# Attention by pairs of units, with one PSUM bank per chunk for context, sums and inverses

**Profiler page.** How to read it: one execution, slowest core, us unless ns; L and a number is a source line. 1 busy time by engine, 2 the same in 40 slices (tenths; PEclk the granted TensorE clock), 3 DMA queues, 4 the chain that set the end, 5 groups by cost and what they waited for, 6 DMA issues and landing times.

```text
span 1341.6 us, 20495 instructions
## 1 busy us (share of the span) xinstructions
PE 1257.7 (94%) x6448; PEld 819.6 (61%) x6448; DVE 1031.1 (77%) x1250; ACT 771.3 (57%) x976; POOL 644.8 (48%) x550
## 2 busy tenths in 40 slices
PE   5979999999999999999999999999877899999997
PEld 4745555555555555555555555554445788888886
DVE  7739797887978889788897888978988865455455
ACT  4465666767667676676756757666753544242333
POOL 2446555757657685575766668565551420000000
PEclk9989999999999999999999999999888999999998
DMA  4683341514315143251432505225111210000000
GB/s 159 232 269 88 87 93 42 135 35 99 85 48 133 29 104 78 55 133 22 112 72 61 133 16 118 65 62 118 41 55 36 83 36 17 0 0 16 0 16 16
DMA packets 56517, 100.67 MB, mean 75 GB/s; under 512 B 25449, under 2 KB 31977, under 8 KB 56073
## 3 DMA queue, kind: packets, MB, share of 16 engines
q1 hardware_dynamic: 56475, 100.14, 29.3%
HBM read 34.89 MB, written 14.81 MB: 37 GB/s over the span
## 4 chain that ended last, share of the span: by engine, by line
PE 70%; DVE 18%; issue 6%; SPq 2%; DMA 1%; ACT 1%; DVEq 0%; POOL 0%; ACTq 0%
PE PS L456 24%; PE PS L587 17%; PE PS L568 10%; PE PS L569 8%; PE PS L715 6%; PE PS L604 4%; DVE ts L1171 3%; DVE EO L1170 2%; DVE EO L1223 1%; DVE sum L1254 1%; DVE stats L1124 1%; SPq L365 1%; DVE EO L1178 1%; DVE yacc L1281 1%; DVE ST L1186 1%
## 5 line engine op out<-in xcount | busy, mean ns | idle before, releaser
L870 ACT ACTIVATE PR<-PS 128x1024 f32<-128x1024 f32 (+1 forms) x320 | 300.1, 938 | 240.6 <-PE PS L569 104.7
L587 PE MATMUL PS<-PR,VS 128*64 128x512 f32 (+3 forms) x1536 | 322.1, 512 | 1.7 <-ACT CX L884 1.7
L890 ACT ACTIVATE PR<-PR 128x1024 f32<-128x1024 f32 (+1 forms) x320 | 311.0, 972 | 0.0
L568 PE MATMUL PS<-QSa,KKa 128*128 128x512 f32 (+3 forms) x768 | 284.2, 378 | 8.4 <-ACT PR L870 6.9
L1223 DVE RECIPROCAL EO<-PS 128x512 f32<-128x512 f32 x64 | 214.5, 3351 | 90.7 <-PE PS L604 70.7
L1030 POOL TENSOR_SCALAR_AFFINE_SELECT PR<-PR 128x256 f32<-128x256 f32 x256 | 157.3, 636 | 258.5 <-ACT PR L890 258.5
L569 PE MATMUL PS<-QSb,KKb 68*128 68x512 f32 (+3 forms) x768 | 256.7, 350 | 0.0
L568 PEld LDWEIGHTS PS<-QSa,KKa 128*128 128x128 f32 x768 | 147.2, 192 | 166.3 <-ACT PR L870 92.3
L456 PE MATMUL PS<-XTh,WF 128*128 (+1 forms) x528 | 178.9, 400 | 2.1 <-DVE yacc L1434 1.8
L1039 POOL TENSOR_TENSOR sumf<-sumf,PR 128x1024 f32<-128x1024 f32 x64 | 157.0, 2453 | 10.6 <-POOL sumf L1039 8.6
L569 PEld LDWEIGHTS PS<-QSb,KKb 68*128 68x128 f32 x768 | 147.8, 192 | 10.0
(11 more groups left out here) (134 smaller groups left out, 2064.9 us busy)
## 6 DMA issues: line engine op xcount, KB each, us to landing
QSa<-ST SPq DMA_DIRECT2D x256, 128.0 KB, 2.4
QSb<-ST SPq DMA_DIRECT2D x128, 128.0 KB, 2.5
KKa<-ks_scratch SPq DMA_DIRECT2D x64, 128.0 KB
WFr<-in_wf SPq DMA_DIRECT2D x17, 384.0 KB, 3.0
ks_scratch<-ST SPq DMA_DIRECT2D x6, 1024.0 KB, 4.2
v_scratch<-V SPq DMA_DIRECT2D x2, 2048.0 KB, 8.0
KKb<-ks_scratch SPq DMA_DIRECT2D x32, 128.0 KB
VS<-v_scratch SPq DMA_DIRECT2D x16, 256.0 KB, 3.3
```

The source lines that it names most:

```text
L568: pe.matmul(dst, KKa[b][:, keys], QSa[:, 2 * p + hh, q], start=True, stop=False)
L587: mm = pe.matmul(CTX[DH * hh:DH * (hh + 1), s0 % CH:s0 % CH + w], VS[b][:, t, :], PR[:, u % NP, col:col + w], start=v in CHUNK_START, stop ...
L870: act.activation(PR[:, u % NP, 0:w], SC[:, u % 2, 0:w], ACT.Tanh, scale=1.0 / (CAP * DH ** 0.5)).then_inc(tanh_done, 1)
L890: act.activation(PR[:, u % NP, 0:w], PR[:, u % NP, 0:w], ACT.Exp, scale=CAP).then_inc(exp_done, 1)
```

**Timings so far.**

- Median of 3 runs: 1341.96 us
- Profiled execution: 1343.3 us, span 1341.6 us
- TensorE matmul busy: 1257.7 us (94%)
- TensorE weight load busy: 819.6 us (61%)
- VectorE busy: 1031.1 us (77%)
- ScalarE busy: 771.3 us (57%)
- GpSimd busy: 644.8 us (48%)
- Chain that ended last: PE 70%, DVE 18%, issue 6%
- L1223 reciprocal, 128x512: 64 times, 3351 ns each
- L1271 output addition, 128x1024: 60 times, 1192 ns each
- L1432 multiplication with a PSUM operand, mostly 128x512: 68 times, 690 ns each

**Reference program.**

```python
x = x + layernorm(attention(layernorm(x)))
x = x + layernorm(moe(layernorm(x)))
# attention: 32 query heads of 64 on 8 key/value groups
q, k = rope(h @ Wq), rope(h @ Wk); v = h @ Wv
scores = (q @ k.T + alibi) / 8
scores = 30 * tanh(scores / 30); scores = where(causal, scores, -inf)
attention = softmax(scores) @ v @ Wo + bo
# moe: softmax router, the two best of 8 experts (SiLU, 176 wide), plus a gated shared expert (704 wide)
```

**Patch.** TensorE issues the scores of two units, then the row sums that fall there, then the values of both units, then their side work; it starts three units ahead. Context, row sums and inverses of a chunk share one PSUM bank, one bank for each of the two chunks, and a chunk's row sums wait until its context is copied. The reciprocal of 128x512 sums (64 equal rows for each head) becomes a transpose of 32x32 blocks, a reciprocal of 16 columns, and a transpose back of that broadcast. The split buffers CTh and CTl are doubled, one for each chunk; the second diagonal accumulator is dropped, and VectorE's order around the rotations changes.

```diff
@@ -64,7 +64,7 @@
     return (diagonal(0) + [both(t, CH, CH, 0, CH) for t in range(4)] + diagonal(1))[u]
 
 
-AHEAD = 4
+AHEAD = 3
 NP = 5
 PU = 10
 NU = 2 * PU
@@ -127,7 +127,7 @@
         PS = ctx.enter_context(nc.psum_tensor("PS", [P, 8, CH], F32))
         SC = PS[:, 0:4, :].rearrange("p (b k) n -> p b (k n)", b=2)
         PV = PS[:, 4:6, :]
-        CTX, SUM = PS[:, 4, :], PS[:, 5, :]
+        CTX = SUM = [PS[:, 4 + c, :] for c in range(2)]
         SD = PS[:, 6:8, :]
 
 
...
@@ -581,10 +582,10 @@
                     pe.wait_ge(exp_done, NU * n + u + 1)
                 if v in CHUNK_START:
                     m = 4 * n + 2 * p + CHUNK_START[v]
-                    if not isinstance(m, int) or m >= 1:
-                        pe.wait_ge(ctx_read, m)
+                    if not isinstance(m, int) or m >= 2:
+                        pe.wait_ge(split_done, m - 1)
                 for hh, t, s0, w, col in unit_pieces(v):
-                    mm = pe.matmul(CTX[DH * hh:DH * (hh + 1), s0 % CH:s0 % CH + w], VS[b][:, t, :],
+                    mm = pe.matmul(CTX[s0 // CH][DH * hh:DH * (hh + 1), s0 % CH:s0 % CH + w], VS[b][:, t, :],
                                    PR[:, u % NP, col:col + w], start=v in CHUNK_START, stop=v in CHUNK_END,
                                    skip_group_check=True)
                 mm.then_inc(pv_done, 1)
@@ -597,15 +598,14 @@
                     pe.wait_ge(pool_summed, POOL_SUMS * (2 * n + p) + SUMMED[2])
                 else:
                     pe.wait_ge(dve_summed, DVE_SUMS * (2 * n + p + 1))
-                if not isinstance(m, int) or m >= 1:
-                    pe.wait_ge(sums_read, m)
-                acc = (sum0, sum1)[c]
+                pe.wait_ge(ctx_read, m + 1)
+                acc = (sum0, sumf)[c]
                 for hh in range(2):
-                    mm = pe.matmul(SUM[DH * hh:DH * (hh + 1), :], ones[:], acc[:, hh, :], start=True, stop=True,
+                    mm = pe.matmul(SUM[c][DH * hh:DH * (hh + 1), :], ones[:], acc[:, hh, :], start=True, stop=True,
                                    skip_group_check=True)
                 mm.then_inc(sums_done, 1)
 
-            def project_out(m, p, projections, halves=(0, 1)):
+            def project_out(m, p, c, projections, halves=(0, 1)):
 
                 pe.wait_ge(split_done, m + 1)
                 pe.wait_ge(proj_read, projections)
@@ -615,9 +615,17 @@
                     if halves[0] == 1 and half == 0:
                         pe.wait_ge(lg_read, 1)
                     for k in (2 * half, 2 * half + 1):
-                        mm = three(SD[:, half, D * (k % 2):D * (k % 2 + 1)], lambda _: CTh[:, k, :],
-                                   lambda _: CTl[:, k, :], lambda _: WOh[:, p, :], lambda _: WOl[:, p, :], [0])
+                        mm = three(SD[:, half, D * (k % 2):D * (k % 2 + 1)], lambda _: CTh[c][:, k, :],
+                                   lambda _: CTl[c][:, k, :], lambda _: WOh[:, p, :], lambda _: WOl[:, p, :], [0])
                 mm.then_inc(y_done, 1)
+
+            def chunk_sums(n, g, b, u, first, last):
+
+                p, v = divmod(u, PU)
+                if v == 0 and not (first and b == 0 and p == 0) and not (last and b == B - 1 and p == 1):
+                    row_sums(n - (p == 0), 1 - p, 1)
+                if v == 4:
+                    row_sums(n, p, 0)
 
             def side(n, g, b, u, first, last):
 
@@ -628,16 +636,12 @@
                 more = not (last and b == B - 1)
                 hoisted = not more and p == 1
                 projections = NPROJ + 2 * n + 2 + (2 if more and p == 1 else 0)
-                if v == 0 and before and not hoisted:
-                    row_sums(n - (p == 0), 1 - p, 1)
                 if v == 1 and before:
                     if b == 0 and p == 1:
                         pe.wait_ge(wo_ready, g + 1)
-                    project_out(m - 2, 1 - p, projections)
-                if v == 3:
-                    row_sums(n, p, 0)
-                if v == (3 if hoisted else 4) and before:
-                    project_out(m - 1, 1 - p, projections)
+                    project_out(m - 2, 1 - p, 0, projections)
+                if v == (3 if hoisted else 6 if p == 1 else 4) and before:
+                    project_out(m - 1, 1 - p, 1, projections)
                 if more and p == 0 and v in (6, 8):
                     if b == B - 1 and v == 6:
                         pe.wait_ge(wq_ready, g + 2)
@@ -657,20 +661,24 @@
                 if v == 9 and not more:
                     row_sums(n, p, 1)
                 if v == 9 and hoisted:
-                    project_out(m, p, projections, (1, 0))
+                    project_out(m, p, 0, projections, (1, 0))
 
             def body(g, first=False, last=False):
                 for b in range(B):
                     n = 2 * g + b
-                    for u in range(NU):
-                        if u + AHEAD < NU:
-                            scores(n, g, b, u + AHEAD)
-                        elif b == 0:
-                            scores(n + 1, g, 1, u + AHEAD - NU)
-                        elif not last:
-                            scores(n + 1, g + 1, 0, u + AHEAD - NU)
-                        context(n, g, b, u)
-                        side(n, g, b, u, first, last)
+                    for u in range(0, NU, 2):
+                        for ahead in (u + AHEAD, u + AHEAD + 1):
+                            if ahead < NU:
+                                scores(n, g, b, ahead)
+                            elif b == 0:
+                                scores(n + 1, g, 1, ahead - NU)
+                            elif not last:
+                                scores(n + 1, g + 1, 0, ahead - NU)
+                        chunk_sums(n, g, b, u, first, last)
+                        for i in range(2):
+                            context(n, g, b, u + i)
+                        for i in range(2):
+                            side(n, g, b, u + i, first, last)
 
             pe.wait_ge(ones_ready, 1)
             for u in range(AHEAD):
...
@@ -872,7 +880,7 @@
 
 
 
-            CONTEXT_COPIED = {1: -1, 4: 0, 11: 1, 14: 2}
+            CONTEXT_COPIED = {1: -1, 5: 0, 11: 1, 15: 2}
 
             def context_copied(n, c):
                 m = 4 * n + c
@@ -881,7 +889,7 @@
                     act.wait_ge(split_done, m - 1)
                 else:
                     act.wait_ge(ks1_stored, 16)
-                act.copy(CX[:, c % 2, :], CTX).then_inc(ctx_read, 1)
+                act.copy(CX[:, c % 2, :], CTX[c % 2]).then_inc(ctx_read, 1)
 
             def exponential(n, u):
 
@@ -1038,18 +1046,20 @@
                     wait_apart(pool, pool_summed, done + k, pool_passed)
                 pool.tensor_tensor(out, a, b, ALU.add).then_inc(pool_summed, 1)
 
-            def first_chunk_sums(n, p):
+            def first_chunk_sums(n, p, part):
                 u, m, done = PU * p, 4 * n + 2 * p, POOL_SUMS * (2 * n + p)
-                wait_apart(pool, mask_done, masked_count(n, u + 2), pool_passed)
-                if not isinstance(m, int) or m >= 2:
-                    wait_apart(pool, sums_done, m - 1, pool_passed)
+                wait_apart(pool, mask_done, masked_count(n, u + 1 + part), pool_passed)
+                if part == 0:
+                    if not isinstance(m, int) or m >= 2:
+                        wait_apart(pool, sums_done, m - 1, pool_passed)
+                    else:
+                        pool.wait_ge(v_stored[1], 16)
+                    pool.tensor_copy(sum0[:, :, 0:P], by_head(u, 0, P)).then_inc(pool_summed, 1)
+                    summed_add(None, done, sum0[:, :, P:CH], by_head(u, P, CH), by_head(u + 1, 0, CH - P))
                 else:
-                    pool.wait_ge(v_stored[1], 16)
-                pool.tensor_copy(sum0[:, :, 0:P], by_head(u, 0, P)).then_inc(pool_summed, 1)
-                summed_add(None, done, sum0[:, :, P:CH], by_head(u, P, CH), by_head(u + 1, 0, CH - P))
-                summed_add(2, done, sum0[:, :, 3 * P:CH], sum0[:, :, 3 * P:CH], by_head(u + 1, 3 * P, CH))
-                summed_add(3, done, sum0[:, :, 2 * P:CH], sum0[:, :, 2 * P:CH],
-                           PR[:, (u + 2) % NP, 0:CH].rearrange("p (h s) -> p h s", h=2))
+                    summed_add(2, done, sum0[:, :, 3 * P:CH], sum0[:, :, 3 * P:CH], by_head(u + 1, 3 * P, CH))
+                    summed_add(3, done, sum0[:, :, 2 * P:CH], sum0[:, :, 2 * P:CH],
+                               PR[:, (u + 2) % NP, 0:CH].rearrange("p (h s) -> p h s", h=2))
 
             def full_sums(n, u):
 
@@ -1059,7 +1069,7 @@
                 wait_apart(pool, exp_done, NU * n + u + 1, pool_passed)
                 if v == 4:
                     if not isinstance(n, int) or n >= 1 or p == 1:
-                        wait_apart(pool, dve_summed, DVE_SUMS * (2 * n + p - 1) + SUMMED[7], pool_passed)
+                        wait_apart(pool, sums_done, 4 * n + 2 * p, pool_passed)
```

(103 more changed lines are left out.)

**After the run.** New time over old: 1.0538, so slower.

The change makes the kernel slower: 1413.71 us (median of 4 runs, 1411.83 to 1416.66) against 1342.26 us before (median of 4 runs), a ratio of 1.0538 with an interval of 1.0519 to 1.0557. The profiled execution took 1416.66 us, its span is 1414.9 us. Before the change the granted clock is 1.00 in every stretch of 50 us between 140 and 890 us; at the ends of the attention it goes down to 0.89, lower than the 0.95 given above.

A forecast was written before the change was run, and what follows sets the result against it. The prediction took TensorE to set the time through the attention (94% busy): 1342 - 48 (pairing) - 23 (diagonal sum) + 45 (new wait) = 1316 us, range 1278 to 1346.

The forecast's parts named there:

- the term for this wait: TensorE at the second chunk's first values: a new wait of some 3 us in 15 steps, 45 us.
- VectorE's way from the first rotation to the end of the split: VectorE's rotations, inverse, output addition and split: 18.4 us from the first query projection's end.
- its side of the race: TensorE, without the pairing's lost time, comes to the second chunk's first values after about 15.2 us.
- The prediction's slower case: The new wait is 7 us in each of 16 steps, 112 us against 71: 1383 us; chance of slower 0.16.
- The pairing: TensorE's attention matmuls: each change of shape and back costs about 0.3 us; pairs remove 160 of 320, 48 us.
- The diagonal sum: TensorE's wait for the last diagonal sum, once in each of 16 batch steps, counted as gone: 22.9 us.

**Why the prediction was wrong.**

**The main cause.** 1316 us was forecast and 1413.71 us measured. The change puts context, sums, inverse and normalised context of a chunk into one PSUM bank, so that the next values into this bank wait until VectorE has split the chunk. In each of 15 steps VectorE does one split behind two rotations of queries, and TensorE stands idle for 5.16 us until it is done. With the inverse and the product put in SBUF, and the bank free after the first transpose of the sums, the kernel took 1343.83 us in place of 1413.71: 69.9 of the 71.4 us lost. With the pairing alone taken back it still took 1399.2 us. So the loss is the bank's, not the pairs'.

**The step that failed** is the term for this wait: "a new wait of some 3 us in 15 steps: 45 us". These waits took 94.6 us, and by the balance below the low clock behind them cost an estimated 43 us more (2.86 us in each of 15 steps). The mechanism was right and the size was not, in three parts.

- VectorE's way from the first rotation to the end of the split was put at 18.4 us; it is 20.3 us. TensorE was put at 15.2 us and came after 15.3 us (535.91 to 551.18), so its side of the race was right. Of the 1.9 us more on VectorE's side, 1.4 are in two passes of the second rotation with their inputs in SBUF: 1.23 and 1.66 us (547.16 and 548.42 in the trace after) beside GpSimd's sums of the first chunk. Before the change, ahead of those sums, the same passes took 0.68 and 0.78 us. The trace before holds the sign of it elsewhere: the low part of a split took 2.75 us beside GpSimd's additions (at 525.30) and 0.77 us behind them (at 534.00). The Trainium skill, GPSIMD Engine Reference, section Specifications, says that GpSimd's SBUF interface is shared with VectorE and that instructions with two SBUF inputs or in a two-port mode contend. The traces agree for passes with two SBUF inputs: with the last rotation moved behind the split they took 2.88 and 3.26 us beside GpSimd's additions, and 0.68 and 1.30 us in the first rotation of the same step. The cast, with one SBUF input, went from 0.79 to 2.75 us; in which mode it ran no run shows.
- A second wait, 1.10 us in the halves without a rotation, came out of the same bank and was left out of the sum. 15 waits of 5.16 us and 16 of about 1.1 us make the 94.6 us.
- Nothing was put down for the clock. Behind the wait it is 0.50 for 3.7 us and more. With TensorE's idle time filled by repeated scores, 60 us of matmuls more, the kernel took 1376.75 us, 37 us less than the change, with the clock at 1.00 behind the wait.

Put into the forecast's own sum, the measured sizes give 1342 - 49 - 11 + 95 + 43 = 1420 us, an estimate 6 us above what was measured (49 us by pairs and 11 us at the diagonal sum, see below). The prediction's slower case, a wait of 7 us in 16 steps and 1383 us, had this same wait, and left out the clock as well.

**The sum by steps of the attention.** A step of the loop took 56.27 us before and 61.58 us after (means of 11 steps: from the wait at 235.22 to that at 854.19 us before, from 248.74 to 926.09 after). Before, a step has one wait, on the diagonal sum:

```profile
516.56 1.08 PE L604 MATMUL PS<-sum,ones 128*64 128x512 f32 x4 [1.30 <-DVE sum L1261]
```

The waits of a step: 5.16 + 1.10 + 0.55 us after, 1.30 before, so 5.51 more. The kernel with repeated scores, whose clock is 1.00 from 290 to 890 us, gives what TensorE's work takes at the high clock: a step of 58.73 less 3.08 of waits and 3.74 of repeats is 51.91. Before, it was 56.27 - 1.30 = 54.97, so pairs save 3.06 us a step. After, it was 61.58 - 6.81 = 54.77, so the low clock costs 2.86. In all 5.51 + 2.86 - 3.06 = 5.31 us a step, 64 us in the twelve steps of the loop; the rest of the loss lies in what stands ahead of the loop and behind it.

**The pairing: right.** 0.3 us for each change of matmul shape, 48 us in all, was forecast; 3.06 us for ten changes a step, 49 us in 16 steps, is what the balance shows. No run shows it alone: with the pairing taken back the waits and the clock changed too. The Trainium skill, TensorEngine Tiling (Array Packing), section Key Properties, says that changing the tiling mode drains TensorE. The trace agrees: the first score behind a values block is followed after 0.34 us, the next after 0.23.

**The diagonal sum: half right.** The diagonal sums, put ahead of the rotations, were to end a wait of 22.9 us; 11.9 us stayed, 0.55 us in each step of the loop and one of 5.4 us near the end.

**What was not seen at all** is that the gain could not have come out even without the bank. With the bank freed early (the 1343.83 us above) the waits moved to the copies of the rotated queries, 9.7 us from the last rotation to the last landing, and the kernel took the time of before, 1343.17 us on that chip. Only with these copies made in two halves of tokens, so that the next scores wait for the first half alone, did it take 1314.52 us against 1340.36 before. The forecast had no term for this path.

**What to carry to other kernels.**

Before a buffer is shared by more stages, take the last reader of the new life, follow the queue of its engine back to the point where the work arrives, and compare this way with that of the engine that wants the buffer; both have to be counted in the new order, and the faster the waiting engine becomes, the less room there is. A wait on TensorE is to be priced with the stretch at the low clock behind it, here an estimated half as much again as the wait (2.86 us behind 5.16). And behind a wait that is taken away look for the next one: here the projection, rotation and copies of the next step's queries were a chain nearly as long.

**What the runs showed of the hardware.**

Added work made the kernel faster: four repeats of a unit's scores in each step, 60 us, took 37 us off, since TensorE then idled 1.42 us in place of 5.16 and its clock stayed at 1.00. Over some 3.7 us behind a wait of TensorE the clock was 1.00 behind each of the twelve waits of 1.30 us before the change. With the early freed bank it was 1.00 behind four of the twelve waits of 2.2 to 2.5 us for the copies, and 0.63 to 0.74 behind the others. Without pairs it was 0.50 behind ten of the twelve waits of 2.7 us, and 0.54 and 0.71 behind the other two. So waits of one length do not always cost the same.

VectorE's passes over operands in PSUM kept their time beside GpSimd: multiplication, cast and low part took 0.68, 0.69 and 0.69 us from the shared bank while GpSimd added (554.06 to 556.19 us), and 1.00, 2.49 and 2.77 us in the same place with their operands in SBUF (521.67 to 527.99 us, bank freed early). So the shared bank made this split faster, and cost more by when it came free.
